# Hardware loops in place of written-out iterations in a four-layer graph network kernel

## The chip, the cores and the metric

The kernel runs on one core of a Trainium2 chip. The metric is the device time of one execution in microseconds. The core has five engines that each follow their own list of instructions: TensorE (PE, matmuls and transposes), VectorE (DVE), ScalarE (ACT), GpSimd (POOL, here mostly the issuer of indirect DMAs) and SyncE (SP, here a DMA issuer). They are kept in step by semaphores alone: this kernel is written without a scheduler, each engine's order and each wait stand in the source.

## The reference

Four graph layers over 12,500 nodes and 200,000 edges that are sorted by destination. Each layer normalises the node features, clips them at zero, and adds the layer's result to `x`.

```python
h = jnp.maximum(_layernorm(x, axis=-1), 0.0)
x = x + _L0_gnn_ref(h, edge_attr3_2x32, src, dst, ...)   # attention, 2 heads
h = jnp.maximum(_layernorm(x, axis=-1), 0.0)
x = x + _L1_gnn_ref(h, edge_index, 12500)                # sum over edges
h = jnp.maximum(_layernorm(x, axis=-1), 0.0)
x = x + _L2_gnn_ref(h, edge_index, edge_attr_4, edge_attr_8, 12500, ...)  # tensor product
h = jnp.maximum(_layernorm(x, axis=-1), 0.0)
x = x + _L3_gnn_ref(h, edge_index, L3_gnn_w, ...)        # attention, 4 heads, by source
```

Layer 0 per edge: `en = feat_src[src]`, `ev = feat_dst[dst]`, a leaky ReLU of `en + ev`, a product with `attn` summed over the features, a softmax over the edges of one destination, then `softmax(en * r_feat * alpha)` over the features, summed by destination. Layer 1 sums `x[src]` by destination. Layer 2 runs a two-layer perceptron with SiLU over 8 radial features of each edge, whose output weights the product of the gathered row `h[src]` with `edge_sh`; the messages are summed by destination. Layer 3 computes four heads of attention scores, a softmax over the edges of one source and the weighted sum of the gathered rows by source.

## The kernel before

The edges are padded to 200,704, laid out as 128 partitions of 1568 columns. A chunk `t` is 16 columns, so there are 98 chunks; two chunks (`k` is 0 or 1) make one of 49 pairs (`PAIRS`). Because edges are sorted by destination, sums by destination are running sums along a partition that restart at each new node (one `tensor_tensor_scan` for each chunk), stored to a table in DRAM from which the last row of each node is gathered. Sums by source need the edges in another order; for that the kernel counts edges per node with matmuls over one-hot matrices (`hot_lo`, `hot_hi`; functions `count`, `compare`), and then finds each edge's rank (`group`, `rank`, `pick`, four groups a chunk) on PE, ACT and DVE in turn. The ranks are worked out beside other stages: 20 chunks of them alone after layer 0's counts (`rank_ahead`), 29 beside layer 0's sums (`ranked`), 49 in the second half of layer 1's pairs.

The stages around the change, in order: layer 0's counts; `rank_ahead`; layer 0's body (gathered rows, DVE operations of 128x1024 elements each); the softmax; layer 0's sums, with ranks in the first 29 pairs and without in the last 20; layer 1's counts and then its ranks, both beside POOL's gathers; layer 2; layer 3's spread (rows scattered into source order, 784 indirect DMAs); layer 3's attention. Short node stages lie between them.

In each stage every engine has a function for one pair, and a helper calls it for all pairs: `pairs(body)` passes the pair's number `i`, `turns(body)` the number and the buffer `s = p % 2`. Both are Python loops, so every iteration is written out as instructions of its own, with constants for addresses and for the values that waits compare with. `K.wait(engine, name, semaphore, value, ...)` puts the waits: for a constant value a plain wait, which the built program then mostly carries in the next operation; for a value that is a register expression the same wait against a register, and after the waits an increment of a semaphore `tick_...` (lines 103 to 116). In the kernel before, the second kind doesn't occur. `Chain` counts an engine's own operations on one semaphore, `c.step` waits for the operation just issued, and `c.restart()` waits for the last and clears the counter; its line (L66) is in the order rows as `L66 ISA`. POOL issues its gathers and scatters in Python loops in all layers, through `turns` only in layer 3.

Two tests in the bodies read whether the pair's number is a constant: `first_chunk(t)` leaves out what has no chunk before it, `known_ge(t, n)` leaves out what has no chunk after it.

Of the kernel before, what the change touches and what calls it, by code (L numbers as in the profile page):

```python
# [17 lines left out]
PAIRS = COLS // (2 * CH)  # L18
# [130 lines left out]
def cols2(i):  # L149

    return bass.ds(i * (2 * CH), 2 * CH)


def build(nc, A, out):
    top = ExitStack()
    with top:
# [74 lines left out]
        def on_all(ap, n=NP):  # L231

            return ap.unsqueeze(0).to_broadcast([n, ap.shape[0]])
# [867 lines left out]
        AHEAD, SENT = 20, 5  # L1101
# [28 lines left out]
        with ExitStack() as st:  # L1130
# [96 lines left out]
            def _(act):  # L1227
# [31 lines left out]
                pairs(rank_ahead, end=AHEAD // 2)  # L1259
# [32 lines left out]
                turns(body)  # L1292
# [4 lines left out]
            @block.tensor  # L1297
            def _(pe):
                by_dst.turn(pe)

                def count(n, t, k):
                    K.wait(pe, "pe", hots, t + 1)
                    for g in range(CH):
                        last = nc.tensor.matmul(N.cnt_ps[n], R.hot_lo[k][:, g, :], R.hot_hi[k][:, g, :], start=False, stop=False)  # L1304
                    last.then_inc(counted, 1)

                def by_destination(i):
                    for k in range(2):
# [5 lines left out]
                turns(lambda p, s: count(1, p + 2 * PAIRS, s))  # L1314
# [8 lines left out]
                pairs(rank_ahead, end=AHEAD // 2)  # L1323
                R.end_pe(pe, AHEAD - 1)
                softmax.pe(pe)

            @block.vector
            def _(dve):
# [22 lines left out]
                pairs(by_destination)  # L1351
                dve.wait_ge(counted, 2 * PAIRS + 1)
                N.prefix(dve, c, 0, first_dst, last_dst, has_dst, None, EDGES)
                turns(by_source)
# [22 lines left out]
                pairs(rank_ahead, end=AHEAD // 2)  # L1377
# [34 lines left out]
                turns(body)  # L1412
# [7 lines left out]
        with ExitStack() as st:  # L1420
# [9 lines left out]
            RANKED = PAIRS - AHEAD  # L1430
# [10 lines left out]
            @block.sync  # L1441
            def _(sp):
                def body(p, s):

                    K.wait(sp, "sp", weighted, 2 * p - 2)
                    sp.dma_start(y_in[s][:, :, :], edge_rows(y_rows)[:, cols2(p), :]).then_inc(rows_in[s], 16)
                turns(body)
# [17 lines left out]
            @block.tensor  # L1465
            def _(pe):
                def add_heads(t, k):

                    K.wait(pe, "pe", divided, t + 1, S.scanned, t)
                    for n in range(HEADS0):  # L1470
                        last = nc.tensor.matmul(S.message(k), ident[0:EP, 0:EP], z[k][:, :, n * FEAT:(n + 1) * FEAT].rearrange("p c f -> p f c"),  # L1471
                                                start=n == 0, stop=n == HEADS0 - 1)
                    last.then_inc(added, 1)

                R.begin_pe(pe)

                def ranked(p, s):
                    for k in range(2):
                        t = 2 * p + k
                        for q in range(2 * k, 2 * k + 2):  # L1480
                            R.group(pe, p, s, q, RANKED - 1)
                        if not first_chunk(t):
                            add_heads(t - 1, 1 - k)
                turns(ranked, end=RANKED)
                R.end_pe(pe, RANKED - 1)

                def alone(p):
                    for k in range(2):
                        add_heads(2 * p + k - 1, 1 - k)
                pairs(alone, first=RANKED)  # L1490
                add_heads(last_chunk, 1)

            @block.scalar
            def _(act):
# [22 lines left out]
                turns(ranked, end=RANKED)  # L1517
# [4 lines left out]
                pairs(alone, first=RANKED)  # L1522
# [6 lines left out]
            def _(dve):  # L1529
# [74 lines left out]
                turns(ranked, end=RANKED)  # L1604
# [11 lines left out]
                turns(alone, first=RANKED + 1)  # L1616
# [75 lines left out]
        with ExitStack() as st:  # L1692
# [7 lines left out]
            MID = PAIRS // 2  # L1700
# [43 lines left out]
            def _(pe):  # L1744
# [10 lines left out]
                pairs(counts, end=MID)  # L1755
# [12 lines left out]
                pairs(body, first=MID + 1)  # L1768
# [15 lines left out]
            def _(act):  # L1784
# [21 lines left out]
                pairs(counts, end=MID)  # L1806
# [4 lines left out]
                pairs(ranks, first=MID + 1)  # L1811
# [3 lines left out]
            def _(dve):  # L1815
# [70 lines left out]
                pairs(counts, end=MID)  # L1886
# [7 lines left out]
                pairs(body, first=MID + 1)  # L1894
# [13 lines left out]
        with ExitStack() as st:  # L1908
# [45 lines left out]
            def _(pe):  # L1954
# [50 lines left out]
                pairs(body)  # L2005

            @block.scalar
            def _(act):
# [50 lines left out]
                pairs(body)  # L2059
# [5 lines left out]
            def _(dve):  # L2065
# [79 lines left out]
                pairs(body)  # L2145
# [157 lines left out]
        with ExitStack() as st:  # L2303
# [49 lines left out]
            MASKS, OWN = 10, 20  # L2353

            @block.sync
            def _(sp):
# [4 lines left out]
                turns(spread, end=MASKS)  # L2361
# [3 lines left out]
                turns(spread, first=MASKS)  # L2365
# [8 lines left out]
                turns(body)  # L2374

            @block.gpsimd
            def _(pool):
# [11 lines left out]
                turns(send, end=OWN)  # L2389
# [3 lines left out]
                turns(send, first=OWN)  # L2393
# [6 lines left out]
                turns(body)  # L2400
# [13 lines left out]
            def _(act):  # L2414
# [15 lines left out]
                turns(spread)  # L2430
# [31 lines left out]
                turns(body)  # L2462
# [4 lines left out]
            def _(dve):  # L2467
# [13 lines left out]
                turns(spread, end=MASKS)  # L2481
# [39 lines left out]
                turns(spread, first=MASKS, end=OWN + 10)  # L2521
# [9 lines left out]
                turns(spread, first=OWN + 10)  # L2531
# [51 lines left out]
                turns(body)  # L2583
# [99 lines left out]
```

## Time and profile before

| | us |
|---|---|
| median of three runs | 13849.14 |
| lowest and highest | 13830.53, 13852.11 |
| the profiled execution | 13830.53 |
| its span | 13828.7 |
| DVE busy | 6496.7 (47%) |
| POOL busy | 7730.1 (56%) |
| PE busy | 4273.6 (31%) |
| ACT busy | 3503.4 (25%) |

The profile is of one execution. Busy time counts operations, not waits, register instructions, branches or the issue of DMAs. The span is the time from the first to the last instruction; 1.8 us lie around it. An idle time is shown with what ended it: an operation on another engine, "issue" (nothing that the profile shows) or "remote" (a release that belongs to no operation that ended at that time). The program executed 79,154 instructions. The granted clock of TensorE was 0.607 of full speed on average.

### The profile page before, as it was taken

Reading aid. Unit: us, or ns where it says so; the run is one execution under the profiler, and the core shown is the slowest. Engines: PE = TensorE matmul, PEld = TensorE weight load, DVE = VectorE, ACT = ScalarE, POOL = GpSimd, SP = SyncE. Lnnn points to the kernel's source line nnn. Section 1 sums busy time; section 2 is a strip of 40 time slices with the busy share of each in tenths; the row PEclk is TensorE's granted clock in tenths of the full one; section 3 lists DMA queues with packets and bytes.
Section 4 is the critical chain, followed back from the end, with each engine's and each line's share of the span. In section 5 each row is a group of like instructions: output and inputs, shape, how many; then the busy total and the mean of one; then the engine's idle time right before and its main releaser. Section 6 shows DMA issues by size and latency. Waiting matters only on the chain. (4 is left out here: it accounts for less than half of the span.)

```text
span 13828.7 us, 79154 instructions
## 1 busy us (share of the span) xinstructions
PE 4273.6 (31%) x22541; PEld 2718.2 (20%) x22737; DVE 6496.7 (47%) x10712; ACT 3503.4 (25%) x5142; POOL 7730.1 (56%) x7963
## 2 busy tenths in 40 slices
PE   2225500026165300025555366666664000000001
PEld 1214400014142100024444222222222000000001
DVE  4752388875155422222222266666665111137762
ACT  0002333323033111123333121222221011136650
POOL 4554577724642166654444555555555677776654
PEclk5556655557576555556666677777776555555555
DMA  6111266521011131100000100000001111123331
GB/s 221 42 29 33 63 231 211 204 80 42 10 45 57 59 106 24 24 17 16 16 17 16 27 21 22 23 21 21 22 21 20 19 41 41 39 70 122 123 104 39
DMA packets 485272, 816.34 MB, mean 59 GB/s; under 512 B 254245, under 2 KB 345782, under 8 KB 434278
## 3 DMA queue, kind: packets, MB, share of 16 engines
q10 hardware_dynamic: 81456, 447.20, 8.5%
q0 software_dynamic: 254464, 156.99, 6.6%
q1 hardware_dynamic: 148918, 207.08, 4.5%
q8 instruction: 186, 3.05, 0.1%
q14 instruction: 248, 2.03, 0.0%
HBM read 402.63 MB, written 407.16 MB: 59 GB/s over the span
## 5 line engine op out<-in xcount | busy, mean ns | idle before, releaser
L1675 POOL DMA_INDIRECT hs<-tab_h,idx x3136 | 2971.5, 948 | 2550.7 <-issue 1082.8
L1203 POOL DMA_INDIRECT en<-tab_s,idx x1568 | 1553.0, 990 | 923.9 <-issue 496.3
L1081 DVE SCALAR_TENSOR_TENSOR picked<-rank_ps,hot_hi 128x98 f32<-128x98 f32 x1568 | 312.9, 256 | 2189.5 <-remote 1350.8
L2398 POOL DMA_INDIRECT hs<-tab_h,idx x784 | 756.9, 965 | 388.9 <-issue 293.1
L2387 POOL DMA_INDIRECT rows_src<-out_rows,pos x784 | 800.2, 1021 | 254.6 <-issue 254.6
L1980 PE MATMUL tp_ps<-w_pair,x 128*128 128x512 f32 x1568 | 930.6, 678 | 11.0 <-DVE prod_b L2120 8.6
L983 PE MATMUL rank_ps<-place_sb,hot_t 128*128 128x98 f32 x3136 | 814.9, 376 | 3.4 <-issue 3.4
L2117 DVE TENSOR_TENSOR prod_a<-tp_ps,zz 128x768 f32<-128x768 f32 x392 | 374.9, 956 | 907.5 <-remote 702.0
L1461 POOL DMA_INDIRECT by_src<-ends_rest,pos_rest x464 | 450.5, 971 | 414.9 <-DVEq L1563 234.9
L983 PEld LDWEIGHTS rank_ps<-place_sb,hot_t 128*128 128x128 f32 x3136 | 663.3, 262 | 8.1 <-issue 5.4
L2212 PE MATMUL turn<-ident,both 128*33 128x128 f32 x16 | 3.6, 418 | 2066.9 <-DVEq L2247 2066.9
L1039 ACT COPY hot_tb<-turn_bank 128x512 bf16<-128x512 bf16 x392 | 229.3, 585 | 1523.9 <-remote 912.5
L1108 POOL DMA_INDIRECT by_src<-ends_ahead,pos_ahead x320 | 318.0, 994 | 500.7 <-PE fresh L1471 201.9
L1021 PE MATMUL turn_bank<-place_sb,ident 128*128 128x98 f32 x784 | 230.8, 388 | 1133.9 <-ACT hot_t L1040 606.2
L698 DVE TENSOR_TENSOR fresh<-fresh,so_far 128x32 f32<-128x32 f32 x294 | 57.8, 197 | 1077.4 <-issue 567.7
L1066 DVE TENSOR_TENSOR hot_lo<-iota_ps,lo_s 128x2048 bf16<-128x2048 f32 x167 | 382.3, 2289 | 291.5 <-remote 223.3
L1968 PE MATMUL hid_ps<-x,w_pair 128*128 128x512 f32 x392 | 281.4, 849 | 711.0 <-ACT x L2016 677.3
L789 DVE TENSOR_TENSOR_SCAN sheld<-skeep,sheld 128x1088 f32<-128x1088 f32 (+1 forms) x196 | 377.8, 1928 | 223.4 <-ACT sheld L781 162.0
L646 DVE TENSOR_TENSOR_SCAN run<-keep,fresh 128x2244 f32<-128x2244 f32 x98 | 473.2, 4828 | 0.8 <-issue 0.6
L1471 PE MATMUL fresh<-z,ident 128*128 128x512 f32 x392 | 369.5, 1077 | 312.9 <-DVE z L1548 300.2
L1304 PE MATMUL cnt_ps<-hot_hi,hot_lo 128*128 128x98 bf16 x2352 | 218.8, 282 | 756.0 <-DVE hot_hi L1068 462.4
L795 DVE COPY sheld<-sheld 128x64 f32<-128x64 f32 (+1 forms) x196 | 42.1, 215 | 858.4 <-ACT out_rows L2428 669.5
(385 smaller groups left out, 14574.6 us busy)
## 6 DMA issues: line engine op xcount, KB each, us to landing
sums<-rows ACTq DMA_DIRECT2D x98, 1088.0 KB
sums<-rows ACTq DMA_DIRECT2D x147, 512.0 KB
hs<-tab_h,idx POOLq DMA_INDIRECT x3920
ev_rows<-zeros ACTq DMA_DIRECT2D x16, 3136.0 KB
en_rows<-en SPq DMA_DIRECT2D x49, 1024.0 KB
raw<-ev_rows ACTq DMA_DIRECT2D x49, 1024.0 KB
en_back<-en_rows ACTq DMA_DIRECT2D x49, 1024.0 KB
r<-in_edge_attr_2x ACTq DMA_DIRECT2D x49, 1024.0 KB
```

The lines of the kernel that those rows point to most:

```text
L646: nc.vector.tensor_tensor_scan(flat(self.run[k][:, :, :]), flat(self.keep[k][:, :, :]), flat(self.fresh), 0.0, ALU.mult, ALU.add).then_inc ...
L789: nc.vector.tensor_tensor_scan(flat(self.run[k]), flat(self.keep[k]), flat(self.fresh[k]), 0.0, ALU.mult, ALU.add).then_inc(self.spread, 1)
L983: nc.tensor.matmul(o, self.hot_t[q][:, b, :], self.place_sb[q][:, :], start=True, stop=False)
L1066: nc.vector.tensor_tensor(self.hot_lo[k][:, :, :], self.iota[:, 0:128].unsqueeze(1).to_broadcast([EP, CH, 128]), lo[:, cols(t)].unsqueeze( ...
L1203: pool.indirect_dma_start(en[s][:, g, :], None, tab_s0, bass.IndirectOffsetOnAxis(ap=idx[s][:, g:g + 1], axis=0)).then_inc(gathered[s], 16)
L1461: pool.indirect_dma_start(by_src, bass.IndirectOffsetOnAxis(ap=pos_rest[:, n:n + 1], axis=0), ends_rest[:, n:n + 1], None).then_inc(sent_a ...
L1471: last = nc.tensor.matmul(S.message(k), ident[0:EP, 0:EP], z[k][:, :, n * FEAT:(n + 1) * FEAT].rearrange("p c f -> p f c"), start=n == 0, ...
L1675: pool.indirect_dma_start(rows[k][:, g, :], None, tab_h, bass.IndirectOffsetOnAxis(ap=idx[k][:, g:g + 1], axis=0)).then_inc(gathered[k], 16)
L1980: nc.tensor.matmul(o, x2[k][:, a, b * EP:(b + 1) * EP], w3_cols, start=True, stop=False)
L2117: made[q] = c.mark(nc.vector.tensor_tensor(prod_a[q % 2][:, :, :, :], wts[:, :, :, 0:3 * MUL], zz[k][:, four, :, :].rearrange("p c n u -> ...
L2387: pool.indirect_dma_start(rows_src, bass.IndirectOffsetOnAxis(ap=pos2[s][:, g:g + 1], axis=0), out_rows[s][:, g, :], None).then_inc(sent_r ...
L2398: pool.indirect_dma_start(rows[PTRS][s][:, g, :], None, tab_h3, bass.IndirectOffsetOnAxis(ap=idx[s][:, g:g + 1], axis=0)).then_inc(gathere ...
```

## The change

`pairs` and `turns` take the engine as their first argument. They write out the first pair (`turns`: the first two), then put the body once (`turns`: twice, for the buffers 0 and 1) into a loop that the engine itself runs (`eng.Fori`), and write out the last `ahead` pairs, or those that the rounds leave over. In the loop the pair's number is a register expression: addresses that depend on it are computed by the engine, waits compare with registers, `first_chunk` and `known_ge` are false. All calls on SP, ACT, PE and DVE are changed, on POOL the two in layer 3 (`send` and `body`). Functions on POOL in layers 0 to 2 that gather and scatter are as before.

```diff
-def pairs(body, first=0, end=PAIRS):
-
-    for i in range(first, end):
+def pairs(eng, body, first=0, end=PAIRS, ahead=False):
+
+
+    body(first)
+    with eng.Fori(first + 1, end - ahead) as i:
         body(i)
-
-
-def turns(body, first=0, end=PAIRS):
-
-    for p in range(first, end):
+    for i in range(end - ahead, end):
+        body(i)
+
+
+def turns(eng, body, first=0, end=PAIRS, ahead=0):
+
+
+    if first == 0:
+        body(0, 0)
+        body(1, 1)
+        first = 2
+    rounds = (end - first - ahead) // 2
+    with eng.Fori(0, rounds) as j:
+        body(2 * j + first, 0)
+        body(2 * j + first + 1, 1)
+    for p in range(first + 2 * rounds, end):
         body(p, p % 2)
...
-                pairs(by_destination)
+                pairs(dve, by_destination)
...
-                pairs(rank_ahead, end=AHEAD // 2)
+                pairs(dve, rank_ahead, end=AHEAD // 2, ahead=True)
...
-                turns(body)
+                turns(dve, body)
...
-                turns(ranked, end=RANKED)
+                turns(dve, ranked, end=RANKED, ahead=1)
...
-                pairs(body)
+                pairs(act, body, ahead=2)
...
-                turns(body)
+                turns(pool, body)
```

The first place is DVE in the body of layer 0. One chunk, as it stands before (`zw`, `r`, `sheld` are its tiles of 128x1024 elements, `alpha` the scores; what is in brackets are the semaphores waited for):

```order
L789 SCALAR_TENSOR_TENSOR sheld<-skeep,sheld 128x1088 [waits spread_laid_s41]
L1395 TENSOR_TENSOR zw<-en_back,sheld 128x1024 [waits scored_s59,back_in_s50,spread_done_s42]
L1397 TENSOR_TENSOR r<-en_back,r_ps 128x1024 [waits rows_brought_s63]
L795 COPY sheld<-sheld 128x64 [waits added_s57]
L1401 TENSOR_REDUCE y_top<-r 128x32 [waits multiplied_s64]
L1403 TENSOR_TENSOR zw<-zw,fifth 128x1024 [waits tilted_s58]
L1405 TENSOR_TENSOR r<-r,y_top 128x1024 [waits chain_v_s4]
L1407 TENSOR_TENSOR zw<-zw,attn 128x1024 [waits chain_v_s4]
L1409 TENSOR_REDUCE alpha<-zw 128x16x2 [waits chain_v_s4]
```

The same chunk in the loop, from its second half on, with the round's end. Lines are 13 higher, and `L107` is the wait helper:

```order
L802 SCALAR_TENSOR_TENSOR sheld<-skeep,sheld 128x1088 [waits spread_laid_s41]
L1408 TENSOR_TENSOR zw<-en_back,sheld 128x1024 [waits spread_done_s42,back_in_s50,scored_s59]
L1410 TENSOR_TENSOR r<-en_back,r_ps 128x1024 [waits rows_brought_s63]
L808 COPY sheld<-sheld 128x64 [waits added_s57]
L1414 TENSOR_REDUCE y_top<-r 128x32 [waits multiplied_s64]
L1416 TENSOR_TENSOR zw<-zw,fifth 128x1024 [waits tilted_s58]
L1418 TENSOR_TENSOR r<-r,y_top 128x1024 [waits chain_v_s4]
L1420 TENSOR_TENSOR zw<-zw,attn 128x1024 [waits chain_v_s4]
L1422 ISA [waits chain_v_s4]
L1422 TENSOR_REDUCE alpha<-zw 128x16x2
L66 ISA [waits chain_v_s4]
L137 REGISTER_ALU
L137 COMPARE_AND_BRANCH
L802 SCALAR_TENSOR_TENSOR sheld<-skeep,sheld 128x1088 [waits spread_laid_s41]
```

The operations are the same, in the same order. New are a register instruction ahead of waits, the chain's wait on an `ISA` of its own ahead of the last reduction, whose output address is now computed, and the two instructions that end a round.

The second place is ACT in layer 2. One chunk before (`x` are the perceptron's activations, `fresh` what is summed next, the DMA stores a pair of sums):

```order
L2033 COPY fresh_3<-msg 128x512 [waits scanned_s68,messaged_s97]
L2011 COPY radial_t<-radial_ps 128x128 [waits hid1_s90,turned_s78]
L2016 ACTIVATE x<-hid_ps,b_pair 128x512 [waits hid2_s92,hid1_s90] x2
L689 COPY keep_3<-cont_dst 128x32x15 [waits scanned_s68]
L715 COPY rows<-run_3 128x512 [waits scanned_s68]
L718 DMA sums<-rows 128x1024 [waits copied_s69]
L2021 ACTIVATE x_1<-hid_ps,b_pair 128x512 [waits tpw_s94,hid2_s92] x2
L2026 COPY zz<-hs_2 128x16x8 [waits taken_s95,gathered1_22]
L1669 COPY idx_3<-src_i 128x16
```

The same chunk in the loop:

```order
L2046 COPY fresh_3<-msg 128x512 [waits made_s2,scanned_s72]
L107 ISA
L2024 COPY radial_t<-radial_ps 128x128 [waits turned_s82,hid1_s94]
L107 ISA
L2029 ACTIVATE x<-hid_ps,b_pair 128x512 [waits hid1_s94,hid2_s96]
L107 REGISTER_ALU
L2029 ACTIVATE x<-hid_ps,b_pair 128x512 [waits hid1_s94,hid2_s96]
L702 ISA [waits scanned_s72]
L702 COPY keep_3<-cont_dst 128x32x15
L728 COPY rows<-run_3 128x512 [waits scanned_s72]
L731 ISA [waits copied_s73]
L731 DMA sums<-rows 128x1024
```

Between the operations now stand register instructions; the two activations that stood as one row have each their own waits with a register ahead, and the copy of the mask and the DMA are preceded by an `ISA` that holds their waits and computes the address.

## Rows read from the trace of the kernel before

**Rows 1.** Page, part 1: busy us (share of the span) xinstructions of each engine.

```profile
PE 4273.6 (31%) x22541; PEld 2718.2 (20%) x22737; DVE 6496.7 (47%) x10712; ACT 3503.4 (25%) x5142; POOL 7730.1 (56%) x7963
```

**Rows 2.** Windows, ten stages: from:to, length, busy us (count), clock, DMA share, GB/s.

```profile
core 0: us, PE busy (x) PEld busy (x) DVE busy (x) ACT busy (x) POOL busy (x), PEclk, DMA share, GB/s
84.00:1080.00 996.00, 223.02 (x2368) 191.04 (x2368) 599.76 (x337) 0.00 (x0) 591.50 (x619) 0.50 0.28 93
1092.00:1683.00 591.00, 353.43 (x2840) 313.19 (x2880) 145.60 (x718) 200.04 (x401) 295.56 (x313) 0.72 0.14 35
1686.00:2893.00 1207.00, 0.00 (x0) 0.00 (x0) 1044.75 (x883) 464.19 (x392) 844.84 (x813) 0.50 0.60 210
2985.00:4349.00 1364.00, 692.19 (x4346) 480.55 (x4404) 527.49 (x1498) 429.19 (x752) 664.85 (x685) 0.67 0.11 35
4349.00:4733.00 384.00, 155.31 (x164) 46.41 (x164) 227.09 (x327) 103.68 (x121) 15.53 (x16) 0.59 0.21 77
4937.00:6105.00 1168.00, 94.63 (x965) 80.89 (x968) 289.03 (x309) 150.54 (x228) 765.25 (x810) 0.51 0.17 48
6105.00:7711.00 1606.00, 848.56 (x6783) 749.77 (x6878) 425.41 (x1826) 592.48 (x1142) 701.76 (x743) 0.69 0.07 16
7873.00:10618.00 2745.00, 1730.53 (x4410) 724.91 (x4409) 1818.52 (x2842) 565.73 (x979) 1479.99 (x1559) 0.77 0.10 21
10919.00:12229.00 1310.00, 2.71 (x10) 2.04 (x10) 193.27 (x252) 203.96 (x297) 992.15 (x983) 0.50 0.13 37
12229.00:13409.00 1180.00, 0.00 (x0) 0.00 (x0) 871.77 (x1078) 744.48 (x733) 756.87 (x784) 0.50 0.37 116
```

**Rows 3.** Page, part 5: one scatter of layer 3's spread; busy, mean ns | idle before.

```profile
L2387 POOL DMA_INDIRECT rows_src<-out_rows,pos x784 | 800.2, 1021 | 254.6 <-issue 254.6
```

**Rows 4.** Waits of layer 2 (7873 to 10618): waiter <- releaser: us in total, times, longest.

```profile
ACT x L2016 <- remote: 1007.2, 62, 30.6
...
DVE prod_a L2117 <- remote: 702.0, 85, 21.0
```

**Rows 5.** Waits of layer 1's ranks (6105 to 7711).

```profile
DVE picked L1081 <- remote: 546.2, 64, 10.9
```

**Rows 6.** Page, part 3: queue, kind: packets, MB, share of 16 engines.

```profile
q8 instruction: 186, 3.05, 0.1%
q14 instruction: 248, 2.03, 0.0%
```

**Rows 7.** Timeline, DVE, layer 0's body: start us, us, operation [idle before <-releaser].

```profile
1747.01 1.23 DVE L1409 TENSOR_REDUCE alpha<-zw 128x32 f32<-128x1024 f32 x1
1748.15 2.42 DVE L789 TENSOR_TENSOR_SCAN sheld<-skeep,sheld 128x1088 f32<-128x1088 f32 x1
1750.60 1.23 DVE L1395 TENSOR_TENSOR zw<-en_back,sheld 128x1024 f32<-128x1024 f32 x1
...
1757.65 1.23 DVE L1409 TENSOR_REDUCE alpha<-zw 128x32 f32<-128x1024 f32 x1
```

**Rows 8.** Timeline, DVE, attention: operations ahead of a standing and of a carried wait.

```profile
12602.82 0.26 DVE L2550 TENSOR_TENSOR score_in<-own_e,hs 128x64 f32<-128x64 f32 x1
12603.24 0.23 DVE L2553 SCALAR_TENSOR_TENSOR score<-score_in 128x64 f32<-128x64 f32 x1 [0.16 <-issue]
...
12613.33 0.22 DVE L2558 TENSOR_TENSOR shift<-most,no_cont_h 128x64 f32<-128x64 f32 x1
12613.58 0.23 DVE L2559 TENSOR_TENSOR shift<-shift,most 128x64 f32<-128x64 f32 x1
```

**Rows 9.** Timeline, DVE, attention: behind the scan, with a counter cleared.

```profile
12604.42 4.83 DVE L646 TENSOR_TENSOR_SCAN run<-keep,fresh 128x2244 f32<-128x2244 f32 x1
12609.45 0.23 DVE L2566 COPY fresh<-weight 128x64 f32<-128x64 f32 x1 [0.20 <-issue]
```

**Rows 10.** Source, L1039 (ACT, once a rank group): duration ns min/median/max, first and last.

```profile
L1039 ACT COPY hot_tb<-turn_bank x392: 573/586/597, 1092.6 to 7700.5; 128x512 bf16<-128x512 bf16 x196
```

**Rows 11.** DMA issues: out<-in engine op xcount, KB each, us to landing.

```profile
tails<-sums SPq DMA_DIRECT2D x2, 68.0 KB, 1.9
```

More of the change, by code:

```diff
@@ L1191, in _ @@
                     index(s, s)
-                turns(body)
+                turns(sp, body, ahead=2)
                 sp.wait_ge(stored, 16 * PAIRS)
@@ L1258, in rank_ahead @@
                             R.count_on(act, 2 * i + k, k, q, AHEAD - 1)
-                pairs(rank_ahead, end=AHEAD // 2)
+                pairs(act, rank_ahead, end=AHEAD // 2, ahead=True)
                 act.wait_ge(R.place_out, AHEAD * GROUPS + 1)
@@ L1322, in rank_ahead @@
                             R.group(pe, 2 * i + k, k, q, AHEAD - 1)
-                pairs(rank_ahead, end=AHEAD // 2)
+                pairs(pe, rank_ahead, end=AHEAD // 2, ahead=True)
                 R.end_pe(pe, AHEAD - 1)
@@ L1483, in ranked @@
                             add_heads(t - 1, 1 - k)
-                turns(ranked, end=RANKED)
+                turns(pe, ranked, end=RANKED, ahead=1)
                 R.end_pe(pe, RANKED - 1)
@@ L1489, in alone @@
                         add_heads(2 * p + k - 1, 1 - k)
-                pairs(alone, first=RANKED)
+                pairs(pe, alone, first=RANKED)
                 add_heads(last_chunk, 1)
@@ L1516, in ranked @@
                         stage(p, s, k, True)
-                turns(ranked, end=RANKED)
+                turns(act, ranked, end=RANKED, ahead=1)
                 def alone(p):
@@ L1521, in alone @@
                         stage(p, None, k, False)
-                pairs(alone, first=RANKED)
+                pairs(act, alone, first=RANKED)
                 exps(last_chunk, 1)
@@ L1754, in _ @@
                 N.begin(0)
-                pairs(counts, end=MID)
+                pairs(pe, counts, end=MID)
                 count(2 * MID, 0)
@@ L1767, in _ @@
                 ranks(0, 0)
-                pairs(body, first=MID + 1)
+                pairs(pe, body, first=MID + 1, ahead=True)
                 R.end_pe(pe, PAIRS - 1)
@@ L1805, in _ @@
                     index(act, k, k)
-                pairs(counts, end=MID)
+                pairs(act, counts, end=MID)
                 chunk(MID, 0)
@@ L1810, in _ @@
                 chunk(MID, 1, 0)
-                pairs(ranks, first=MID + 1)
+                pairs(act, ranks, first=MID + 1, ahead=True)
                 S.finish(act)
@@ L1885, in body @@
                         add_up(2 * p + k, k)
-                pairs(counts, end=MID)
+                pairs(dve, counts, end=MID)
                 count(2 * MID, 0)
@@ L1893, in _ @@
                 add_up(2 * MID + 1, 1)
-                pairs(body, first=MID + 1)
+                pairs(dve, body, first=MID + 1, ahead=True)
                 for q in range(2, GROUPS):
@@ L2004, in body @@
                         products(t, k, 3)
-                pairs(body)
+                pairs(pe, body, ahead=True)
             @block.scalar
@@ L2144, in body @@
                             prepare(c, t + 1, 1 - k, i + k)
-                pairs(body)
+                pairs(dve, body, ahead=True)
                 dve.wait_ge(laid, 2 * PAIRS)
@@ L2360, in _ @@
                 sp.wait_ge(hd_placed, 16 * NB)
-                turns(spread, end=MASKS)
+                turns(sp, spread, end=MASKS)
                 sp.wait_ge(own_placed, 16 * NB * LISTS)
@@ L2461, in _ @@
                 mask(0, 0)
-                turns(body)
+                turns(act, body, ahead=2)
                 S.store(act, last_chunk, 1, PAIRS - 1)
@@ L2480, in spread @@
                         H.free(dve)
-                turns(spread, end=MASKS)
+                turns(dve, spread, end=MASKS)
                 dve.wait_ge(own_come, 16 * LISTS)
@@ L2520, in _ @@
                 c.restart()
-                turns(spread, first=MASKS, end=OWN + 10)
+                turns(dve, spread, first=MASKS, end=OWN + 10)
                 dve.wait_ge(got_own, 16 * LISTS)
@@ L2530, in _ @@
                 c.restart()
-                turns(spread, first=OWN + 10)
+                turns(dve, spread, first=OWN + 10)
                 for ins in S.start():
@@ L2582, in _ @@
                 c.restart()
-                turns(body)
+                turns(dve, body, ahead=1)
         K.recycle()
```

27 lines of the change are left out of this document (12 added, 15 removed).

## The prediction, made before the changed kernel ran

> **What bounds the kernel now.** I read the page's first part, then busy time by stage, then the waits, then single rows. [Rows 1] show no engine at its peak over the whole span: POOL 7730.1 us (56%), DVE 6496.7 (47%), PE 4273.6, ACT 3503.4. [Rows 2] split this into ten stages, which hold 12,551 of the 13,828.7 us. They have different limits. Layer 0's body (1207 us) is DVE's: 1044.75 us busy, 87%. In layer 1's counts (1168 us), layer 3's spread (1310) and mostly layer 3's attention (1180) POOL issues gathers or scatters without a break; one of them takes 1021 ns and 0.32 us more pass before the next (254.6 us of idle time over 784) [rows 3]. The rank stages (591, 1364 and 1606 us) and layer 2 (2745 us) are nobody's: in layer 2 DVE is busy 66%, PE 63%, POOL 54%. There a chain runs PE to ACT to PE to DVE, and an engine mostly waits for the engine before it. [Rows 4] show that a large part of these waits ends on "remote": ACT waits 1007.2 us in 62 pieces in layer 2 and DVE 702.0 us in 85, a release that comes long after PE's last recorded work. The same line stands in layer 1's ranks: DVE 546.2 us, 64 times [rows 5].
>
> The change touches none of the arithmetic and none of the transfers. POOL's own program up to layer 2 stays written out. So what is bought or paid lies in the order in which the other engines' sequencers get through waits, registers, branches and instruction blocks.
>
> **What is removed.** DVE, ACT, PE and SP lose most of their written-out instructions; the same instructions are executed, from fewer places. The fetch of instructions moves 3.05 + 2.03 MB, 0.1% of the transfer engines' time [rows 6]. 3.05 MB in 186 packets is 16,384 B a packet and 2.03 MB in 248 is 8,192 B; 5.08 MB over 79,154 instructions is 64 B each, so a packet is a block of 256 or of 128 instructions. If the written-out stream starved an engine, the DVE rows of layer 0's body would show a hole each 128 instructions. [Rows 7] show the first and the last of ten operations in a row (1747.01 to 1757.65); each starts before or within 0.03 us of the end of the one before it, as L1395 does: 1750.60 − (1748.15 + 2.42). This goes on over hundreds of instructions. The fetch is hidden; taking it away is worth 0.
>
> **What is added: waits that stand alone (term 1).** In the loop the value of a wait is computed in a register. The first order excerpt shows it: a `REGISTER_ALU` or an `ISA` ahead of the operation, a wait of its own, and an `ISA` ahead of `alpha`'s reduction that now holds the wait for the chain. What a wait costs when it stands alone, not carried by the operation, can be read before the change: behind L2550 the wait stands alone with a counter's increment, and L2553 starts 12603.24 − (12602.82 + 0.26) = 0.16 us after its end. Where the operation carries it, L2558 to L2559, it is 12613.58 − (12613.33 + 0.22) = 0.03 [rows 8]. So 0.13 us, of which I take 0.12, for each wait that stands on the path. With a counter cleared as well it is 12609.45 − (12604.42 + 4.83) = 0.20 [rows 9], 0.17 over the carried one for two extra sequencer instructions.
> Layer 0's body: per chunk the scan's result (L1395), the freeing of `sheld` (L795) and the `ISA` ahead of `alpha`: 2 × 0.12 + 0.17 = 0.41; the other waits (`brought`, `tilted`) were over while a 1.2 us operation ran. 98 chunks: 40 us, all on DVE's path.
> Rank groups: 392 of them (the count of L1039's row [rows 10]), each with at least the hand-overs PE to ACT, ACT to PE, PE to DVE. By 0.12 each 0.36; ACT and PE have shorter queues ahead of the operation, I take 0.30: 118 us.
> Layer 2, ACT in the second order excerpt: 98 chunks with six hand-overs (`radial_t`, `x` twice, `msg`, `fresh`, the scan): by 0.12 each 0.72; several lie beside one another, I take 0.45: 44 us.
> Sum stage without ranks: 40 chunks × 0.41 = 17. Attention: DVE is busy 871.77 of 1180 us [rows 2] beside POOL; four waits × 0.12 × 98 = 47, half under POOL's 16 gathers: 24. Counts and spread: 0, since POOL or a 2.3 us compare covers them.
> Sum 243. From both sides: 0 if all falls into waits that something else ends, and 500 if each register computation costs a sequencer step of 0.08 us as well (half of the 0.17 above), which doubles it. Nothing excludes a gain (rival C).
>
> **What is added: loop ends (term 2).** Each round ends with `REGISTER_ALU` and `COMPARE_AND_BRANCH`. No row shows a branch. The nearest is the 0.17 us for two sequencer instructions; with the operation behind it waiting for an empty queue I take 0.30. Rounds: layer 0 counts 48 + 23, ranks 8, body 23; sum stage 13 + 9; layer 1 23 + 22; layer 2 47; layer 3 23 + 23: 262. In the latency chains all engines pass their ends at much the same time, and in POOL's stages they are covered; half counts: 262 × 0.30 / 2 = 39. Bounds 0 and 79.
>
> **What is added: blocks fetched again (term 3).** A body of 128 instructions or less touches one block or two, a longer one two or more. DVE's body of layer 0 has about 78 instructions for two pairs with waits, branch and registers counted and lies over a block's edge as I lay it out; the rank bodies have 109 to 175 on DVE and some 630 to 670 on PE (blocks of 256). Going back asks for a block that has been left. Whether it is still held no row shows, as the kernel before never goes back. Lower bound 0. A block that has to come costs about a small transfer: `tails`, 68 KB, lands 1.9 us after its issue [rows 11]. Rounds of loops that lie in more than one block: 8 + 23 + 13 + 22 + 23 = 89. I take one fetch a round: body and attention, 46 × 1.9 = 87; the other 43 rounds are in chains where another engine's wait covers most, 43 × 1.9 × 0.3 = 25. Term 3: 112. The upper bound, every block of these rounds on DVE (16 + 46 + 39 + 44 + 46 = 191) and PE (32 + 39 + 66 = 137): 328 × 1.9 = 623.
> The Trainium skill ("Runtime: NRT & Kernel Launch", Instruction fetch mechanics) says that a taken branch out of the current window of two pages has to fetch its target by DMA before execution goes on, and that kernels prefer to be unrolled for this reason. By that rule bodies within two blocks pay nothing, and term 3 shrinks to the rank stages' 43 rounds (25 to 82 us); no run so far shows it. The sum above does not use it.
>
> **The sum.** 243 + 39 + 112 = 394, on the profiled run's 13,830.5 (span 13,828.7 and 1.8 around it): 14,225. The median of the runs shown is 18.6 higher; by it 14,243. I take 14,230.
>
> **Rivals.**
> A. All but DVE's own stage is covered. For it: "remote" waits and POOL end most idle time, and an engine that arrives 0.1 us later at a wait that lasts 10 us loses nothing. Against: the releases come after the arrival, and what stands behind the release (a wait alone costs its 0.12 after it) isn't covered. Left: the 40 of DVE's own stage less a few that the waits behind it take up, on 13,830.5: 13,850, no change that can be told.
> B. The refetch is the main cost: every block of the long bodies comes anew, 243 + 39 + 623 = 905, 14,735. For: PE's rank bodies, 630 to 670 instructions, span three or four blocks of 256. Against: a fetch can be asked for ahead, as it is now, and engines in a chain wait beside one another.
> C. Faster. The place is layer 2, the price the late releases [rows 4]: 62 waits of 16 us each on ACT. They are late while POOL issues without a break. If they depend on how PE's and ACT's sequencers stand (a wait queued in the operation, or alone) or on where POOL is in its list, the shifted rhythm can shorten them. With half of 1007.2 gone: −504 + 394, 13,720. It decides from 394 / 1007 = 39% of these waits on. Against: POOL's program is the same, and nothing in the change makes POOL pause.
>
> **How the numbers follow.** Forecast (slower by some per cent, terms of size between bounds) 0.67, B 0.13, A 0.10, C 0.10. A measurement can tell about 0.2% (28 us) from no change. Slower 0.80, same 0.10, faster 0.10. The range: below, the lower ends of all terms, 13,850; above, B nearly whole, 14,700. Left out are C, half of A and a part of B.
>
> **What would show it.** Term 1: the DVE chunk of layer 0's body, now 10.65 us undisturbed (L1409 at 1747.01 and at 1757.65), becomes about 11.05, with holes of 0.15 us behind the scan (L802 in the new numbering) and ahead of `alpha`. If the chunk stays at 10.65, term 1 is wrong. Term 2: one hole more each second pair of DVE. Term 3: holes of 1 to 2 us at each round in body, attention and rank stages, and more bytes in the instruction queues than the program has: fewer bytes than 5.08 MB would say that loops run from what is held. POOL's stages (layer 1's counts, the spread) should keep their 1168 and 1310 us within 1%. Layer 2 shorter than 2745 us would be C. The forecast is wrong if the stage times sum to less than before, or if the late releases move by more than 400 us either way, since no term holds them.

## The result and the profile after

The changed kernel takes 14,373.78 us (median of four timed runs, 14,353.31 to 14,417.91), against 13,839.83 for the kernel before beside it: 1.0405 times, 95% interval 1.0354 to 1.0455. It is slower by 534 us. The profiled execution was the fastest of all, 14,255.31 us with a span of 14,253.5; over the profiled 13,828.7 before that is 425 us, and the trace can only place these.

Part 1 of the page after: the engines work as long as before to within 0.5%, so all of the difference is waiting; before is [rows 1].

```profile
PE 4280.2 (30%) x22737; PEld 2720.9 (19%) x22737; DVE 6517.9 (46%) x10712; ACT 3518.6 (25%) x5142; POOL 7739.8 (54%) x7963
```

The stages of the changed kernel (windows: from:to, length, busy us and count of PE, PEld, DVE, ACT, POOL, clock, DMA share, GB/s). The two sum windows of [rows 2] and the two of layer 1 stand here as one each; before, drawn the same way, these were 1748 and 2774 us.

```profile
84.00:1098.00 1014.00, 220.44 (x2371) 192.29 (x2372) 598.97 (x338) 0.00 (x0) 591.16 (x619) 0.50 0.28 91
1107.00:1706.00 599.00, 344.83 (x2880) 303.88 (x2879) 145.12 (x708) 199.94 (x401) 295.06 (x312) 0.73 0.13 33
1713.00:3321.00 1608.00, 0.00 (x0) 0.00 (x0) 1058.21 (x883) 472.79 (x391) 847.43 (x812) 0.50 0.46 157
3413.00:5184.00 1771.00, 840.77 (x4568) 514.65 (x4568) 760.02 (x1827) 533.70 (x874) 680.70 (x701) 0.67 0.13 43
5385.00:8194.00 2809.00, 957.76 (x7846) 836.33 (x7846) 717.86 (x2133) 745.00 (x1370) 1469.81 (x1555) 0.61 0.11 29
8356.00:10990.00 2634.00, 1740.26 (x4409) 742.62 (x4409) 1816.68 (x2842) 564.30 (x979) 1488.41 (x1559) 0.79 0.10 22
11290.00:12604.00 1314.00, 2.71 (x10) 2.04 (x10) 193.57 (x252) 203.84 (x297) 992.87 (x983) 0.50 0.14 37
12604.00:13826.00 1222.00, 0.00 (x0) 0.00 (x0) 871.36 (x1078) 746.14 (x731) 758.63 (x785) 0.50 0.35 111
```

| stage | before, us | after, us | change |
|---|---|---|---|
| layer 0 counts | 996 | 1014 | +18 |
| ranks ahead | 591 | 599 | +8 |
| layer 0 body | 1207 | 1608 | +401 |
| layer 0 sums | 1748 | 1771 | +23 |
| layer 1 | 2774 | 2809 | +35 |
| layer 2 | 2745 | 2634 | −111 |
| layer 3 spread | 1310 | 1314 | +4 |
| layer 3 attention | 1180 | 1222 | +42 |

They sum to +420 of the 425. One stage holds nearly all of it, one is faster, and the rest pays 130 us. The instruction queues, which [rows 6] show with 186 and 248 packets, now have (page, part 3):

```profile
q14 instruction: 94, 0.77, 0.0%
q8 instruction: 32, 0.52, 0.0%
```

126 packets in place of 434, 1.29 MB in place of 5.08, for 94,853 executed instructions. The 32 larger packets are PE's, for a whole program in which its rank loops alone run 43 rounds; of the smaller ones 8 came in layer 0's body (1713 to 3321), where DVE's and ACT's loops run 23 rounds each. So the loops' blocks are not fetched again in each round: they run from blocks that are held.

**Layer 0's body, in two regimes.** Busy time of the operations on `alpha` alone, one a chunk, in two stretches. The kernel before:

```profile
1900.00:2700.00 800.00, 77.24 (x63) 0.50 0.61 214
```

The changed kernel, in the same stretch and in one after POOL has ended its issues:

```profile
1900.00:2700.00 800.00, 46.61 (x38) 0.50 0.45 145
2900.00:3200.00 300.00, 33.11 (x27) 0.50 0.50 185
```

800 us hold 63 chunks before (12.7 us each) and 38 after (21.1); later, without POOL, 300 us hold 27 (11.1). In detail, DVE's timeline in the later stretch (start us, us, operation, idle before):

```profile
3019.04 1.23 DVE L1422 TENSOR_REDUCE alpha<-zw 128x1024 f32 x1
3020.18 2.42 DVE L802 TENSOR_TENSOR_SCAN sheld<-skeep,sheld 128x1088 f32<-128x1088 f32 x1
3022.88 1.23 DVE L1408 TENSOR_TENSOR zw<-en_back,sheld 128x1024 f32<-128x1024 f32 x1 [0.29 <-DVE sheld L802]
3024.02 1.21 DVE L1410 TENSOR_TENSOR r<-en_back,r_ps 128x1024 f32<-128x1024 f32 x1
...
3028.78 1.23 DVE L1420 TENSOR_TENSOR zw<-zw,attn 128x1024 f32<-128x1024 f32 x1
3030.14 1.23 DVE L1422 TENSOR_REDUCE alpha<-zw 128x1024 f32 x1
```

The chunk is 3030.14 − 3019.04 = 11.10 us; [rows 7] give 10.64. From the scan to L1408 there are 3022.88 − (3020.18 + 2.42) = 0.28 us, where it was 0.03, and ahead of L1422 3030.14 − (3028.78 + 1.23) = 0.13. These are the waits of term 1. Earlier, while POOL issues, DVE's timeline reads otherwise:

```profile
2297.60 2.43 DVE L802 TENSOR_TENSOR_SCAN sheld<-skeep,sheld 128x1088 f32<-128x1088 f32 x1 [6.48 <-ACT sheld L794]
2300.41 1.23 DVE L1408 TENSOR_TENSOR zw<-en_back,sheld 128x1024 f32<-128x1024 f32 x1 [0.38 <-DVE sheld L802]
...
2302.90 1.23 DVE L1414 TENSOR_REDUCE y_top<-r 128x32 f32<-128x1024 f32 x1
2307.26 1.23 DVE L1416 TENSOR_TENSOR zw<-zw,fifth 128x1024 f32<-128x1024 f32 x1 [3.12 <-issue]
...
2313.70 2.43 DVE L802 TENSOR_TENSOR_SCAN sheld<-skeep,sheld 128x1088 f32<-128x1088 f32 x1 [1.58 <-ACT sheld L794]
2316.42 1.23 DVE L1408 TENSOR_TENSOR zw<-en_back,sheld 128x1024 f32<-128x1024 f32 x1 [0.29 <-DVE sheld L802]
2321.30 1.22 DVE L1410 TENSOR_TENSOR r<-en_back,r_ps 128x1024 f32<-128x1024 f32 x1 [3.65 <-ACT r_ps L1255]
```

DVE waits for ACT: for `fifth` ahead of L1416, for `sheld` ahead of the scan, for `r_ps` ahead of L1410. And ACT, in its own timeline (ACTq is its sequencer issuing a DMA), starts `fifth` 2306.09 − (2300.41 + 1.23) = 4.45 us after `zw` is there:

```profile
2305.32 0.70 ACTq L1304 DMA_DIRECT2D y_rows<-r  x1
2306.09 1.02 ACT L1291 ACTIVATE fifth<-zw 128x1024 f32<-128x1024 f32 x1 [7.68 <-issue]
2308.86 1.04 ACT L789 COPY skeep<-cont_dst 128x1024 f32 x1 [1.75 <-issue]
2311.68 1.87 ACT L794 COPY sheld<-raw 128x1024 f32<-128x1024 f32 x1 [1.77 <-issue]
2320.14 1.02 ACT L1255 COPY r_ps<-r 128x1024 f32<-128x1024 f32 x1 [6.58 <-issue]
```

What it does meanwhile is in no busy time. The view by source line has the sequencer's own instructions (count, duration ns min/median/max, first and last). The waits of the helper (L116) and its register additions (L107), 1900 to 2700:

```profile
L116 DVEq EVENT_SEMAPHORE  x261: 21/21/50, 1900.9 to 2699.0; - x131
L116 ACTq EVENT_SEMAPHORE  x225: 3/700/1479, 1901.2 to 2699.1; - x113
```

```profile
L107 ACTq ALU_OP  x46: 3/700/1399, 1911.7 to 2680.9; - x46
```

A wait instruction of ACT has a median of 700 ns there, and so has a register addition, which waits for nothing; of DVE 21 ns. SP's sequencer takes as long; its register addition at the round's end:

```profile
L137 SPq ALU_OP  x8: 691/694/711, 1957.2 to 2584.3; - x8
```

The wait helper's line in layer 2, where POOL issues too (1559 indirect DMAs in 2634 us):

```profile
L116 ACTq EVENT_SEMAPHORE  x874: 17/38/38, 8435.8 to 10885.1; - x175
```

38 ns. So ACT's sequencer goes through layer 0's body in steps: an instruction of 0.70 us and a pause of 0.70: the three that issue the store of `y_rows` start at 2302.53, 2303.93 and 2305.32, the last of them shown above. A sequencer instruction and its pause are called a slot below. A round of four chunks has 61 sequencer instructions on ACT: 61 × 1.40 / 4 = 21.4 us a chunk, and chunks of 21.0 and 22.4 are what the trace shows, one after another. This was the theory for the experiments.

One rival to a fixed step is one step for each DMA that POOL issues. All engines, in an early and in a later stretch of the same stage:

```profile
1800.00:1900.00 100.00, 0.00 (x0) 0.00 (x0) 49.94 (x41) 22.28 (x19) 75.61 (x81) 0.50 0.46 145
1920.00:2700.00 780.00, 0.00 (x0) 0.00 (x0) 398.83 (x329) 181.22 (x147) 595.76 (x558) 0.50 0.44 144
```

In the later one POOL issues 558 in 780 us, one each 1.40 us like ACT's slots; in the early one it is 81 in 100, one each 1.23 us, and the chunks already take 21.0 to 22.6 us. So the step isn't POOL's issue. POOL slows at about the same time in the kernel before, too (47 in the 60 us from 1840, 556 in the 780 us from 1920).

### The profile page after: what moved, and what is told of

It is laid out like the page before. It is cut to its first block and busy times, and to the rows that moved or that the text cites. A ratio compares the mean times of both kernels' runs of the same rounds, so it can differ in the third digit from the quotient of the medians.

```text
span 14253.5 us, 94853 instructions
## 1 busy us (share of the span) xinstructions
PE 4280.2 (30%) x22737; PEld 2720.9 (19%) x22737; DVE 6517.9 (46%) x10712; ACT 3518.6 (25%) x5142; POOL 7739.8 (54%) x7963
## 5 line engine op out<-in xcount | busy, mean ns | idle before, releaser
L1976 PE MATMUL hid_ps<-radial_t,w_pairs 128*128 128x128 f32 x1568 | 340.3, 405 | 511.8 <-issue 325.2
```

## The experiments

All times are ratios to the kernel before, run beside them. `turns_out` and `pairs_out` are the Python loops of the kernel before, so a call with them is written out.

**e1: one loop of the changed kernel written out again, ACT's in layer 0's body.**

```diff
-                turns(act, body, ahead=1)
+                turns_out(act, body, ahead=1)
```

> The changed kernel, with one loop written out again: ACT's in layer 0's body. Theory (ACT's sequencer is the cost): in the trace of the changed kernel the chunk of this stage takes 21.0 to 22.4 us from 1780 to 2850, while POOL issues, and each sequencer instruction of ACT takes 0.7 us and a pause of 0.7; a round of four chunks has 61 of them, 61 x 1.4 / 4 = 21.4. Written out ACT has 9 for a pair, so the chunk goes back to 12.6 us, the stage from 1601 to about 1230 us, the whole to 1.01 to 1.015 of the kernel before. Rival (DVE's waits and counters: 64 semaphore increments a round, 64 x 1.4 / 4 = 22.4): the chunk stays above 20 us and nothing is won. Second rival (the prediction's term 1, DVE's own standing waits): the chunk stays where it is too.

1.0250 (1.0197 to 1.0304), against 1.0405. The stage fell from 1590 us (first to last chunk) to 1330, but not to 1190: DVE took over. `alpha` in the same stretch, and DVE's wait instructions:

```profile
1900.00:2700.00 800.00, 66.24 (x54) 0.50 0.56 191
```

```profile
L116 DVEq EVENT_SEMAPHORE  x382: 4/700/1594, 1899.7 to 2699.0; - x191
```

54 chunks, 14.8 us each, and DVE's median is now 700 ns. DVE has 42 sequencer instructions a round, 42 × 1.40 / 4 = 14.7. The expected 12.6 us and 1.01 to 1.015 were wrong because I had counted ACT's alone.

**e2: the kernel before with this one loop alone.**

```diff
-                turns_out(act, body, ahead=1)
+                turns(act, body, ahead=1)
```

> The kernel before, with one loop: ACT's in layer 0's body. Theory of ACT's sequencer: the chunk goes from 12.6 to 21.4 us while POOL issues, about +370 us, 1.025 to 1.03. Rival of DVE's increments: DVE has 18 for a pair as before, 12.6 us stay, below +50 us. If a part of the damage needs both engines in a loop, this is clearly less than what e1 takes away.

1.0279 (1.0218 to 1.0340), +380 us. `alpha` and then all engines in the two stretches:

```profile
1900.00:2700.00 800.00, 45.36 (x37) 0.50 0.45 146
2900.00:3200.00 300.00, 34.33 (x28) 0.50 0.52 196
```

```profile
1900.00:2700.00 800.00, 0.00 (x0) 0.00 (x0) 405.51 (x339) 184.28 (x150) 614.27 (x572) 0.50 0.45 146
2900.00:3200.00 300.00, 0.00 (x0) 0.00 (x0) 298.05 (x254) 132.70 (x112) 0.00 (x0) 0.50 0.52 196
```

37 chunks in 800 us (21.6), and 28 in 300 (10.7, so ACT's loop costs nothing there). The second view says what changed in between: POOL, 614 us busy in the first, is at rest in the second, while the transfers move more, 196 against 146 GB/s. One loop on one engine brings nearly the whole loss of the stage.

**e4: ACT's waits without the tick increment.** The changed kernel; the built program can then carry most waits in the operations again.

```diff
-        if ticking:
+        if ticking and not self.quiet:
             eng.sem_inc(self.sem("tick_" + who), 1)
...
+                K.quiet = True
                 turns(act, body, ahead=1)
+                K.quiet = False
```

> The changed kernel, where ACT's waits in layer 0's body are not followed by the increment of the tick semaphore; most waits are then carried by the operation again, and a round of four chunks has 47 sequencer instructions instead of 61, registers and branch as before. Theory, each sequencer instruction of ACT a slot of 1.4 us: 47 x 1.4 / 4 = 16.5 us a chunk while POOL issues, stage about 1360 us. Rival, DVE's increments set it: 21.4 stays. Rival, ACT's increments are the slots (36 a round, 24 of them ticks): back to 12.6.

1.0288 (1.0220 to 1.0357).

```profile
1900.00:2700.00 800.00, 60.10 (x49) 0.50 0.53 175
```

49 chunks in 800 us, 16.3 us; four in a row were 15.40, 17.07, 15.15 and 18.20, their mean 16.46. The count of sequencer instructions, 47, gave 16.5. Registers and the branch are as before, increments of ACT fell to a third: neither is the measure.

**e7: no loop at all, but more waits.** The kernel before, ACT in layer 0's body:

```diff
+                        for _ in range(8):
+                            act.wait_ge(added, t + 1)
+                            act.sem_inc(K.sem("tick_act"), 1)
                         K.wait(act, "act", added, t + 1)
```

> The kernel before, no loop and no register anywhere, but ACT in layer 0's body waits eight times more in each chunk for what it has waited for, each wait an instruction of its own with a tick (16 for a pair). Where nothing is issued by POOL that costs 8 x 0.06 = 0.5 us on ACT's side and next to nothing on DVE's. Theory, sequencer instructions are slots of 1.4 us while POOL issues: the chunk goes from 12.6 us (18 slots a pair) to between (9 + 16) x 1.4 / 2 = 17.5 and (18 + 16) x 1.4 / 2 = 23.8 us, by what counts as a slot. Rival, the loop itself (branch, registers, fetch) makes the slots: 12.6 us stay.

1.0191 (1.0145 to 1.0238).

```profile
1900.00:2700.00 800.00, 56.39 (x46) 0.50 0.50 166
```

46 chunks, 17.4 us: (9 + 16) × 1.40 / 2 = 17.5, the lower of the two counts that had been left open. Without POOL the chunk was 10.64. The rival "the loop itself" is out: constant waits in written-out code cost the same 1.4 us each.

**e9: a quarter of the bytes.** As e2, with three loads of the stage cut; `r_in` and the node and gathered rows keep old values in the rest of the tile, so the output isn't the reference's. One of the three:

```diff
-                    act.dma_start(r_in[s][:, :, :], own_rows_of(p)).then_inc(rows_in, 16)
+                    act.dma_start(r_in[s][:, 0:CH // 2, :], own_rows_of(p, CH // 2)).then_inc(rows_in, 16)
```

> As e2 (the kernel before, ACT's loop in layer 0's body), but in that stage the loads of the random numbers, of the node rows and of the gathered rows read a quarter of their columns (a quarter of the bytes, the rest of the tile is left as it was). As many transfers are issued. In e2 the stage moves some 150 GB/s and ACT's steps take 1.4 us; in layer 2, with some 20 GB/s and as dense gathers, ACT's steps are 0.02 to 0.05 us. Theory, the slots come with the traffic of the transfers: the chunk falls from 21.4 us well below, to between 10.64 and 17. Rival, the slots come with ACT issuing transfers while POOL issues gathers, whatever their size: 21.4 us stay.

1.0271 (1.0252 to 1.0291), as e2.

```profile
1900.00:2700.00 800.00, 46.60 (x38) 0.50 0.31 87
```

38 chunks at 87 GB/s, where e2 had 37 at 146. The volume of the traffic isn't what makes the slots. One difference that remains is that ACT issues four DMAs a pair here and one in layer 2. Attention lies between: two a pair, and in the changed kernel 336 of ACT's 1331 sequencer instructions there took 0.7 us. But DVE issues no DMA, and took these steps in e1. What starts them isn't shown.

**e8: ACT's and DVE's loops of layer 0's body both written out.**

> The changed kernel with ACT's and DVE's loops of layer 0's body both written out. In e1, with ACT's written out, DVE took over: 42 sequencer instructions a round, 42 x 1.4 / 4 = 14.7 us a chunk, and 14.7 were measured. With both out the chunk must be 12.6 while POOL issues and 10.64 without. Then the stage is back at 1190 us and what is left over the kernel before is the price of all other loops: by the profiles +18 counts, +7 ranks, +16 sums, +35 layer 1, -111 layer 2, +49 attention, in all about 0 to +30 us, 1.000 to 1.003.

1.0099 (1.0067 to 1.0131).

```profile
1900.00:2700.00 800.00, 77.25 (x63) 0.50 0.62 214
```

63 chunks, as before: the whole loss of the stage came with these two loops. SP's loop stayed, and its register additions at L137 still have a median of 700 ns, so its slots cost nothing here. The remaining 1% is above the expected 1.000 to 1.003, and more than the profile's +420 − 401 = 19 us would have been. Of e8 and e6 (below), run on one chip, the profiles can be compared by stage, from first to last operation: e8 has 20 us more in the counts, 35 in the ranks ahead, 42 in the sums, 14 in layer 1, 68 in attention and 60 less in layer 2, 119 of the 123 us between their profiled 13,742 and 13,620. So the other loops do cost. That a part of it was hidden in the first pair of profiles by differences from one execution to the next is likely, not shown.

**e12: attention written out too.**

> e8 (the changed kernel with ACT and DVE written out in layer 0's body) with layer 3's attention written out too (SP, POOL, ACT, DVE). In e8 attention took 1203 us against 1140 in e6 on the same chip. Theory: ACT's and DVE's steps in slots (there 27% of ACT's were of 0.7 us) cost it; written out 60 us come back, ratio 1.005. Rival: those 60 us are DVE's standing waits (98 chunks x 0.6 us); then too they come back, but the trace of e8 shows few steps of 0.7 us in the chunks of 9.8 us, which were 9.15.

1.0082 (1.0066 to 1.0098): with e8's interval this tells nothing. The stage does:

```profile
12190.00:13371.00 1181.00, 0.00 (x0) 0.00 (x0) 870.89 (x1078) 743.32 (x733) 756.88 (x785) 0.50 0.37 116
```

1181 us against the 1222 of the changed kernel, and 1180 before; in all three the spread took 1057 us, in e8 it took 1008, and attention moves with it, so only these three are compared. So attention's loops cost 41 us, where the forecast had 24. In e12 none of ACT's 383 sequencer instructions there took 0.7 us, against the 336 of the changed kernel; how much of the 41 us these are, and how much waits that stand alone, stays open.

**e3, e5, e6: layer 2.** The kernel before with loops in layer 2 alone: on all four engines (e3), on PE (e5), on SP, ACT and DVE (e6).

> The kernel before, with loops in layer 2 alone (SP, PE, ACT, DVE). In the two profiles the stage went from 2734 to 2623 us. If that is real and the stage's own, this kernel is faster than the kernel before by about 100 us, 0.99 to 0.995. Rival, by the prediction's term 1 and 2: slower by 30 to 70 us, and the 111 us are a matter of how the stages before shifted it.

> The kernel before, with one loop: PE's in layer 2. The four kernels with all of layer 2's loops need 53.7 to 54.6 us a pair there, those without 56.0 to 56.4. Theory: the waits that end late are for PE's increments, and PE's sequencer lets them out earlier when its own waits stand alone ahead of the matmuls; then this loop alone gives the gain, 54 to 55 us a pair, 0.993 to 0.996. Rival: it is the waiting side (ACT and DVE), then the pair stays at 56 us here.

> The kernel before, with loops in layer 2 on SP, ACT and DVE, and PE written out. Theory of PE's side: 56 us a pair or some tenths more for the waits that stand alone, 1.000 to 1.002. Rival, the waiting side: 54 us, 0.993 to 0.996. If both e5 and e6 gain a part, the late releases are shifted by any change of rhythm.

e3 0.9928 (0.9897 to 0.9959), e5 1.0012 (0.9996 to 1.0028), e6 0.9953 (0.9931 to 0.9975). Layer 2 in e3, its late waits, and those of the changed kernel; [rows 4] have before:

```profile
7871.00:10500.00 2629.00, 1782.74 (x4376) 748.93 (x4376) 1809.03 (x2830) 561.06 (x968) 1473.16 (x1550) 0.77 0.11 22
```

```profile
DVE prod_a L2130 <- remote: 511.4, 111, 17.5
ACT x L2029 <- remote: 509.2, 45, 32.7
```

```profile
ACT x L2029 <- remote: 596.5, 48, 24.2
...
DVE prod_a L2130 <- remote: 501.4, 80, 32.3
```

The stage is 2629 us in place of 2745. "Remote" waits of ACT for `x` fell from 1007.2 to 509.2 us, in the changed kernel to 596.5, those of DVE from 702.0 to 511.4. DVE's `prod_a` by source line, with PE's loop alone (e5) and with the others (e6):

```profile
L2130 DVE TENSOR_TENSOR prod_a<-tp_ps,zz x392: 947/958/959, 7834.4 to 10547.6; 128x768 f32<-128x768 f32 x196
L2130 DVE TENSOR_TENSOR prod_a<-tp_ps,zz x392: 948/957/959, 7831.5 to 10485.7; 128x768 f32<-128x768 f32 x196
```

The gain is real, it belongs to the stage, and most of it comes with the waiting side's loops: from the first of these operations to the last it is 2720.4 us before, 2713.2 in e5, 2654.2 in e6 and 2626.1 in e3. My theory of PE's sequencer was wrong. Why a standing wait on ACT and DVE shortens a late release was not settled. e3 is faster than both kernels, by 0.7% than the one before.

**e10 and e11: what sets the 12.6 us of the kernel before?** e3 with one and with two increments less a chunk on DVE.

```diff
-                        topped = c.mark(nc.vector.tensor_reduce(y_top, y_heads, AX.X, ALU.max))
+                        nc.vector.tensor_reduce(y_top, y_heads, AX.X, ALU.max)
```

> e3 (loops in layer 2 alone, the rest written out) with one counter increment less for each chunk of DVE in layer 0's body: the maximum y_top isn't marked, the subtraction that reads it waits for the next operation's mark. A chunk there took 12.6 us while POOL issued, 9 x 1.4, and DVE has 9 operations, each with an increment. Theory, DVE's increments are the slots: 8 x 1.4 = 11.2 us, some 70 chunks x 1.4 = 100 us less, 0.986 of the kernel before. Rival, DVE's operations are the slots whatever they increment, or another engine's steps: 12.6 us stay, 0.993 as e3.

> As e10, with one more increment taken away (the subtraction's own; ACT's store of y waits for the scores' mark instead): 7 in a chunk. Theory of increments: 7 x 1.4 = 9.8, below the 10.64 us of DVE's work, so 10.64 to 11.2 us, 0.981 to 0.986. Rival: 12.6 us, 0.993.

0.9931 (0.9915 to 0.9947) and 0.9939 (0.9925 to 0.9953), as e3.

```profile
1900.00:2700.00 800.00, 78.27 (x64) 0.50 0.61 212
```

```profile
1900.00:2700.00 800.00, 78.47 (x64) 0.50 0.61 212
```

64 chunks in 800 us in both, 12.5 us. Increments do not set the 12.6 us, against what I had expected (11.2 and 10.64 to 11.2 us). 12.6 us are nine times 1.40, and DVE has nine operations a chunk; whether these are the slots, or something on ACT, stays open.

## Why the prediction was right, and where it was not

The direction and the size held: 14,230 forecast, 14,374 measured, inside the range. The sum did not come out of its terms: the term that it missed by most is nearly the whole effect, and that the total came near is luck.

- **Blocks fetched again (term 3), 112 us: wrong, it was 0.** PE's 32 instruction packets for the whole program leave none for a fetch in each round: its rank loops, with some 630 to 670 instructions, ran 8, 13 and 22 rounds from what was held. Layer 0's body had 8 packets of the other engines for 23 rounds. The Trainium skill ("Runtime: NRT & Kernel Launch", Instruction fetch mechanics) has a taken branch out of a window of two pages fetch its target; with a window of two blocks of 256 instructions PE's rank bodies would have fetched in each round, and these packets disagree. With the 2048 instructions that the same section gives PE's buffer, the trace agrees. Rival B falls with the term.
- **Waits that stand alone (term 1), 243 us: the price was right, the place wrong.** 0.41 us a chunk was forecast for layer 0's body, 11.10 − 10.64 = 0.46 was measured where POOL rests. But I had priced them from rows of attention in which nothing slowed the sequencer, and looked at DVE's path alone. The step of the prediction that failed is the sentence that the other waits "were over while a 1.2 us operation ran": on ACT, 61 sequencer instructions for four chunks do not fit behind its operations when each takes 1.40 us. That is +401 us for 40 forecast. The profile before could have been asked: the same chunk takes 10.64 us in [rows 7] and 1207 / 98 = 12.3 on average in [rows 2], so something other than DVE's work set the pace for most of the stage, and I explained the stage as DVE's. [Rows 7] are of the stage's first twelve chunks, the ones before that began.
- **Rank groups, 118 us: too high.** Ranks ahead +8, sums +23, layer 1 +35, 66 in all with the loop ends in them; by e8 and e6 91.
- **Layer 2, +44 us: wrong in sign**, −111. This is rival C's effect at about a fifth of the size it was priced at. ACT's late waits fell by 410.7 us, 41% (C had half, and said that 39% would decide), but the stage gave back 111 us: a microsecond of late wait less was not one of time less, as other waits grew, ACT's for DVE's `msg` from 474.8 to 516.4 us. It decided nothing since the loss in layer 0 was larger. The prediction had named late releases that move by more than 400 us as a sign that it is wrong, since no term holds them; this sign came.
- **Attention, 24 us: too low, 41 to 68.** How much of it is term 1's kind is open, by the 0.7 us steps of ACT there.
- **Loop ends (term 2), 39 us: not seen by itself.** In layer 0's body without POOL the chunk pitches run 11.11, 11.20, 11.22, 11.19 and none of four is longer by 0.3; e2, with the loop on ACT alone, has 10.64 throughout. There it is below 0.1 us a round.
- **Rival A** is out by e2 and e7: costs that waits and POOL should cover were not covered, and were largest while POOL issued.

So three terms that were too high, by 112 (blocks), 155 (layer 2) and 52 us (ranks), were set against one that was too low by 361 (layer 0's body, 401 of the 425 us between the profiles), for which the prediction had no mechanism. The signs named for the spread (1310 to 1314 us) and for layer 0's chunk without POOL (11.05 forecast, 11.10 measured) came as told. What stays unplaced is that the timed runs are some 118 us over the profiled execution, in e8 68 us, and in e3 not.

## What to carry to other kernels

Before code is put into a loop, count what the loop adds to each engine's sequencer (registers, waits of their own, address moves), not only on the engine that bounds the stage; then look whether the stage has chunks of two lengths. Here the stage that had them, 10.64 and 12.6 us for the same work, was the one that paid 1.40 us for every instruction added on the engine with the most. Instruction fetch was no reason for or against a loop here. Put the loop where the profile of a trial shows a gain, here layer 2 alone, and leave the rest written out.

## What the runs showed of the hardware

- While POOL issues indirect DMAs in layer 0's body, the sequencer that sets the pace steps at 1.40 us an instruction (0.70 and a pause of 0.70), whatever the instruction: 61, 47, 42 and 50 instructions for four chunks gave 21.4, 16.5, 14.7 and 17.5 us a chunk. Of ACT and DVE it is the one with the most of them; DVE's are 21 ns beside ACT in this state, and 700 once ACT has few. SP's, 700 ns too beside either, cost nothing. It begins two (e7) to twelve (before) chunks into the stage and ends with POOL's last issue. Neither POOL's interval (1.23 or 1.40 us) nor the volume of the transfers (87 or 146 GB/s) changed the step.
- In layer 2 and in layer 1, where POOL issues gathers too (one each 1.69 us in layer 2, each 1.44 in layer 1's counts), it doesn't occur on ACT or DVE: the median wait instruction takes 17 to 50 ns. In attention 336 of ACT's 1331 sequencer instructions took 0.7 us.
- Loops of over 600 instructions on PE ran without fetching again (32 packets for 43 rounds), and so did DVE's and ACT's in layer 0's body (8 packets for 23 rounds).
- A loop on ACT alone costs nothing where ACT has slack and POOL rests: 10.64 us a chunk with it and without.
